# Group rows of edges addressed row by row per partition, statistics in another instruction form, and one gate spread by a matrix product

### What does this kernel compute?

```python
# layer 0: attention over edges
e = leaky_relu(sum_d(q[dst] * k[src]));  alpha = segment_softmax(e, dst)
rst = segment_sum(v[src] * alpha, dst) + h @ Wres.T
# layer 1
out = segment_sum((h @ W)[src] * (edge_attr @ edge_w), dst) + b
# layer 2 (own layer norms with weights, 8 heads of 16 features)
h = _layer_norm(h, ln1_g, ln1_b);  ft = h @ W_attn
agg = segment_sum(ft[src] * segment_softmax(sum_d(ft[src] * ft[dst]) / 4, dst), dst)
pm = segment_max(relu(h @ W_pool + b_pool)[src], dst)     # 0 where a node has no edge
gate = sigmoid((h @ W_gself + pm @ W_gneigh + b_gate) @ W_gr + b_gr)      # one number per head
h2 = (elu(agg) * gate) @ W_hr + b_hr + h
h2 = _layer_norm(h2, ln2_g, ln2_b);  out = elu(h2 @ W_si + b_si) + h2
# layer 3: normalised graph convolution with self loops
out = relu(segment_sum((h @ W)[row] * norm, col) + b)
```

### Which lines change?

A group's rows in the edge tables are now addressed with partition p holding rows 4p to 4p+3 (`(p w c)`) and no longer w x 128 + p (`(w p c)`), so that the four rows of a partition lie side by side in memory, 2 KB; the tables of indices follow (`edge_row`, `edge_at`). The raw edge attributes keep the old address (`attr_rows`). The small operations on mean and variance become scalar_tensor_tensor with a constant tile in place of tensor_scalar, and the negative mean is no longer written where the root is refined on DVE: the product `NB` there takes the mean itself. Where ScalarE makes the roots (layer 2's first pass), the eighth tile of each block is normalised on ScalarE as the others and not on GpSimd. In layer 2's second pass the gate is loaded as 8 rows of 512, spread to 128 partitions by one product with a 8 x 128 matrix of ones, and read from PSUM by DVE; its "+1" is applied once, in the softmax stage. The tables of begins of layer 1 and of both passes of layer 2 have new numbers, and in the tables' stage a few steps change places.

```diff
-                g.iota(edge_row[:, :], pattern=[[P, T]], base=N, channel_multiplier=1).then_inc(mapped, 1)
-                g.iota(edge_in[:, :], pattern=[[1, L]], base=N, channel_multiplier=L).then_inc(mapped, 1)
+                g.iota(edge_row[:, :], pattern=[[EG, groups], [1, EW]], base=N, channel_multiplier=EW).then_inc(mapped, 1)
+                g.iota(edge_in[:, :], pattern=[[1, L]], base=0, channel_multiplier=L).then_inc(mapped, 1)
...
+        def negative_mean(v, sm, st, tiles):
+
+            return v.scalar_tensor_tensor(out=sm[:, NMEAN, 0:tiles], in0=means(st), scalar=-1.0, in1=unit[:, 0:tiles],
+                                          op0=ALU.mult, op1=ALU.mult)
+
+        def variance(v, sm, st, tiles):
+
+            return v.scalar_tensor_tensor(out=sm[:, VAR, 0:tiles], in0=squares(st), scalar=1.0 / C, in1=eps[:, 0:tiles],
+                                          op0=ALU.mult, op1=ALU.add)
+
+        def scaled_eps(v, sm, st, tiles):
+
+            return v.scalar_tensor_tensor(out=sm[:, EPS2, 0:tiles], in0=squares(st), scalar=EPS / C,
+                                          in1=eps_sq[:, 0:tiles], op0=ALU.mult, op1=ALU.add)
+
...
             return t.rearrange("e c -> (e c)")[bass.ds(g * EG * width, EG * width)].rearrange(
+                "(p w c) -> p w c", w=EW, p=P)
+
+        def attr_rows(g):
+
+            return attr_e.rearrange("e c -> (e c)")[bass.ds(g * EG * 16, EG * 16)].rearrange(
                 "(w p c) -> p w c", w=EW, p=P)
...
-            v.tensor_tensor(sm[:, NB, :], sm[:, NMEAN, :], sm[:, RSTD, :], ALU.mult).then_inc(signal, 1)
+            v.scalar_tensor_tensor(out=sm[:, NB, :], in0=means(st), scalar=-1.0, in1=sm[:, RSTD, :], op0=ALU.mult,
+                                   op1=ALU.mult).then_inc(signal, 1)
...
+                self.tiles = W if roots_on_act else W - 1
...
                     ch.link(pair_stats(v, self.st[0][h], self.x0[h], W))
-                    negative_mean(self.st[0][h], sm)
-                    v.tensor_scalar(sm[:, VAR, :], squares(self.st[0][h]), 1.0 / C, EPS, ALU.mult, ALU.add
-                                    ).then_inc(self.var_ready[0], 1)
+                    if self.on_pool:
+                        negative_mean(v, sm, self.st[0][h], W)
...
-                    if not self.roots_on_act:
-                        inverse_root(g, self.root_link[k], at, sm, W, self.var_ready[k], self.rstd_ready[k])
+                    inverse_root(g, self.root_link[k], at, sm, W, self.var_ready[k], self.rstd_ready[k])
                     g.wait_ge(self.rstd_ready[k], at)
                     self.rows_free(g, i, h, k)
                     g.sem_inc(self.passed, 1)
                     g.tensor_scalar(dst[h % 2][:, W - 1, :], src[h][:, W - 1, :], sm[:, RSTD, W - 1:W],
                                     sm[:, NB, W - 1:W], ALU.mult, ALU.add).then_inc(self.last_ready[k], 1)
 
...
-                steps = {"O_ROOTH": lambda i, h: root(i, h, 0, self.nh, self.u),
-                         "O_ROOT3": lambda i, h: root(i, h, 1, self.n3, self.x3)}
+                steps = {}
+                if not self.roots_on_act:
+                    steps = {"O_ROOTH": lambda i, h: root(i, h, 0, self.nh, self.u),
+                             "O_ROOT3": lambda i, h: root(i, h, 1, self.n3, self.x3)}
...
-                    v.tensor_scalar(sm[:, VAR, :], squares(st), 1.0 / C, EPS, ALU.mult, ALU.add
-                                    ).then_inc(self.var_ready[k], 1)
+                    if not self.roots_on_act:
...
-                        act.activation(gate[:, :], gate[:, :], ACT.Tanh).then_inc(gate_ready, 1)
+                        act.activation(gate[:, :], gate[:, :], ACT.Tanh).then_inc(gate_link, 1)
+                        act.wait_ge(gate_link, 1)
+                        act.activation(gate[:, :], gate[:, :], ACT.Identity, bias=1.0).then_inc(gate_ready, 1)
...
-                    sp.dma_start(attr[h][:, :, :], group_rows(attr_e, g)).then_inc(loaded[h], 16)
+                    sp.dma_start(attr[h][:, :, :], attr_rows(g)).then_inc(loaded[h], 16)
...
-                    v.tensor_scalar(small[h][:, NMEAN, :], means(st[h]), -1.0, None, ALU.mult)
-                    v.tensor_scalar(small[h][:, VAR, :], squares(st[h]), 1.0 / C, EPS, ALU.mult, ALU.add
-                                    ).then_inc(var_ready, 1)
+                    variance(v, small[h], st[h], EW).then_inc(var_ready, 1)
...
-            gate = bufs("gate", [P, EG])
+            gate = bufs("gate", [8, EG])
...
-            AT = dict(LOAD=0.000, LOADG=0.627, LOADX=1.087, AGG=0.000, ELUX=0.256, ATT=1.439, HSUM=0.946, STATSH=2.514,
-                      ROOTH=1.691, NH=2.422, TH=2.000, YT=2.988, YZ=2.658, EZ=3.524, X3=4.812, ST1=7.990, STATS3=5.208,
-                      ROOT3=3.853, N3=6.049, ST2=7.990)
+            AT = dict(LOAD=0.000, LOADG=1.792, LOADX=1.279, AGG=0.000, ELUX=1.331, ATT=1.942, HSUM=1.409, STATSH=2.703,
+                      ROOTH=3.138, NH=2.681, TH=2.411, YT=3.341, YZ=3.203, EZ=3.709, X3=4.265, ST1=5.113, STATS3=4.773,
+                      ROOT3=5.909, N3=5.390, ST2=7.864, GATE=1.075)
...
-                    wait(sp, att_ready, g + 1 - U)
+                    wait(sp, gate_spread, g + 1 - U)
                     sp.sem_inc(sp_passed, 1)
-                    sp.dma_start(gate[h][:, :], by_head(gate_d, g)).then_inc(loaded_g[h], 16)
+                    sp.dma_start(gate[h][:, :], gate_d[:, bass.ds(g * EG, EG)]).then_inc(loaded_g[h], 16)
...
-                    act.wait_ge(loaded_g[h], 16 * (i + 1))
-                    act.activation(gate[h][:, :], gate[h][:, :], ACT.Identity, bias=1.0).then_inc(lift_ready, 1)
...
+                def spread_gate(i, h):
+                    at = i * U + h + 1
+                    pe.wait_ge(loaded_g[h], 16 * (i + 1))
+                    wait(pe, att_ready, at - 1)
+                    pe.matmul(bk(3), head8[:, :], gate[h][:, :], start=True, stop=True).then_inc(gate_spread, 1)
...
-                    v.wait_ge(lift_ready, at)
+                    v.wait_ge(gate_spread, at)
                     wait(v, h2_sum, at - U)
                     ch.link(v.scalar_tensor_tensor(out=att[h][:, :], in0=agg[h][:, :], scalar=1.0, in1=ex[h][:, :],
                                                    op0=ALU.add, op1=ALU.max))
-                    v.scalar_tensor_tensor(out=att[h][:, :], in0=att[h][:, :], scalar=-1.0, in1=gate[h][:, :],
+                    v.scalar_tensor_tensor(out=att[h][:, :], in0=att[h][:, :], scalar=-1.0, in1=bk(3),
                                            op0=ALU.add, op1=ALU.mult).then_inc(att_ready, 1)
 
...
-                    v.tensor_scalar(sm[:, NMEAN, :], means(st), -1.0, None, ALU.mult)
-                    v.tensor_scalar(sm[:, VAR, :], squares(st), 1.0 / C, EPS, ALU.mult, ALU.add).then_inc(signal, 1)
+                    negative_mean(v, sm, st, EW)
+                    variance(v, sm, st, EW).then_inc(signal, 1)
```

More of the change, by code:

```diff
@@ L158, in bass_gnn @@
         heads8 = sb("heads8", [P, 8])
+        head8 = sb("head8", [8, P])
         wg8 = sb("wg8", [P, 2, 8])
@@ L182, in bass_gnn @@
         half = sb("half", [P, 2 * EW])
+        eps = sb("eps", [P, 2 * EW])
+        eps_sq = sb("eps_sq", [P, 2 * EW])
+        unit = sb("unit", [P, 2 * EW])
         src_i = sb("src_i", [P, T], I32)
@@ L226, in bass_gnn @@
             edge_in = sb("edge_in", [P, L], I32, ctx)
+            in_tile = sb("in_tile", [P, L], I32, ctx)
+            tile_of = sb("tile_of", [P, L], I32, ctx)
             after = sb("after", [P, 1], F32, ctx)
@@ L319, in _ @@
                 act.preload_act_table_set("natural_log_exp_and_others")
[L320 to L323, removed]
                 act.wait_ge(count_ready, 1)
@@ L329, in _ @@
                 act.activation(guess2[:, :], guess[:, :], ACT.Square).then_inc(guessed, 1)
+                act.wait_ge(parts_ready, 1)
+                for k, dst in enumerate((bias3, biassi, biashr, bias1)):
+                    for j in range(3):
+                        act.dma_start(dst[j:j + 1, :], part[:, k, j, :]).then_inc(spread, 16)
                 act.wait_ge(spread, 16 * 12)
@@ L339, in _ @@
                 g.memset(half[:, :], -0.5).then_inc(pool_ok, 1)
-                g.wait_ge(pool_ok, 3)
+                g.memset(head8[:, :], 1.0).then_inc(pool_ok, 1)
+                g.memset(eps[:, :], EPS)
+                g.memset(eps_sq[:, :], EPS * EPS)
+                g.memset(unit[:, :], 1.0)
+                g.wait_ge(pool_ok, 4)
                 g.affine_select(out=ident[:, :], in_=ident[:, :], compare_op=ALU.not_equal, fill=1.0, base=0,
@@ L352, in in_head @@
                                     channel_multiplier=sign * mult).then_inc(pool_ok, 1)
-                in_head(heads, (-DH, 0, 1), 1, 4)
-                in_head(heads, (-DH, 0, 1), -1, 5)
+                in_head(heads, (-DH, 0, 1), 1, 5)
+                in_head(heads, (-DH, 0, 1), -1, 6)
+                in_head(head8, (DH, 1, -DH), 1, 7)
```

(57 more changed lines are left out.)

23 lines of the change are left out of this document (7 added, 16 removed).

### Where does the old version spend its time?

The page is one execution under the profiler, slowest core; times in us unless marked ns, Lnnn a source line. Parts: engine busy times, 40 slices in busy tenths (PEclk is TensorE's granted clock), DMA queues, the critical chain, the costliest instruction groups (busy, mean ns, idle before and its releaser), DMA issues. The chain is left out here.

```text
span 4162.4 us, 62182 instructions
## 1 busy us (share of the span) xinstructions
PE 2982.3 (72%) x15381; PEld 2033.7 (49%) x15381; DVE 3182.2 (76%) x7823; ACT 2675.8 (64%) x6241; POOL 2523.5 (61%) x2463
## 2 busy tenths in 40 slices
PE   3777772677875888888886999989973878633333
PEld 2444441455553566666664555555542666432332
DVE  5999996788997899999996877787766777533333
ACT  2988982577886688787776777787762766400000
POOL 3777770677774666666664655566630333477777
PEclk9999996788887889998997989999986998755555
DMA  3777773899886455555555556666654888643332
GB/s 106 251 245 240 246 246 111 236 258 260 284 279 236 124 190 194 185 198 189 180 193 170 189 197 202 200 225 201 204 178 146 248 241 243 182 122 120 113 121 80
DMA packets 588476, 815.08 MB, mean 196 GB/s; under 512 B 94711, under 2 KB 375400, under 8 KB 588328
## 3 DMA queue, kind: packets, MB, share of 16 engines
q1 hardware_dynamic: 528144, 724.07, 53.7%
q0 software_dynamic: 56448, 88.63, 7.8%
q10 hardware_dynamic: 3768, 1.08, 0.1%
HBM read 460.47 MB, written 356.25 MB: 196 GB/s over the span
## 5 line engine op out<-in xcount | busy, mean ns | idle before, releaser
L573 POOL DMA_INDIRECT l_xin<-t_n,l_index x588 | 656.0, 1116 | 204.3 <-issue 179.6
L573 POOL DMA_INDIRECT l_xin<-in_x_dram,l_index x392 | 452.4, 1154 | 177.4 <-issue 121.7
L2255 ACT ACTIVATE l_hT<-ps 128x1024 f32<-128x1024 f32 x49 | 50.2, 1024 | 483.8 <-PE ps L2270 483.8
L529 POOL TENSOR_TENSOR l2b_small<-l2b_small,half 128x4 f32<-128x4 f32 x98 | 116.1, 1184 | 353.9 <-DVE l2b_small L2153 353.9
L1488 POOL DMA_INDIRECT row_map<-edge_row,scat_i x196 | 206.4, 1053 | 173.3 <-POOLq L81 106.0
L573 POOL DMA_INDIRECT l_xin<-t_x,l_index x196 | 212.7, 1085 | 109.7 <-issue 60.4
L1493 POOL DMA_INDIRECT smap_i<-row_map,src_i x196 | 215.8, 1101 | 71.2 <-issue 65.6
L579 POOL DMA_INDIRECT out_dram<-l_res,l_index x196 | 205.1, 1046 | 65.8 <-issue 57.9
L529 POOL TENSOR_TENSOR l1n_small<-l1n_small,half 128x8 f32<-128x8 f32 x98 | 168.0, 1714 | 83.9 <-DVE l1n_small L1059 83.7
L2276 PE MATMUL ps<-w,l_total 128*128 128x128 f32 x392 | 101.7, 441 | 162.5 <-DVE l_total L2298 162.5
L2269 PE MATMUL ps<-ident,l_xin 128*128 128x128 f32 x196 | 84.4, 431 | 185.4 <-DMA l_xin<-t_n,l_index 185.4
(11 more groups left out here) (385 smaller groups left out, 10449.4 us busy)
## 6 DMA issues: line engine op xcount, KB each, us to landing
l0n_x<-in_x_dram SPq DMA_DIRECT2D x49, 512.0 KB, 5.4
hd_e<-l_hT SPq DMA_DIRECT2D x98, 256.0 KB, 5.0
t_x<-l0n_x SPq DMA_DIRECT2D x49, 512.0 KB, 6.0
t_n<-l0n_n SPq DMA_DIRECT2D x49, 512.0 KB, 6.4
l0m_x<-in_x_dram SPq DMA_DIRECT2D x49, 512.0 KB, 8.1
t_x<-l0m_x SPq DMA_DIRECT2D x49, 512.0 KB, 6.0
t_n<-l0m_n SPq DMA_DIRECT2D x49, 512.0 KB, 3.0
l1n_x<-t_x SPq DMA_DIRECT2D x49, 512.0 KB
```

The lines of the kernel that those rows point to most:

```text
L529: g.tensor_tensor(sm[:, RSTD, t], sm[:, VAR, t], half[:, t], ALU.pow).then_inc(link, 1)
L573: g.indirect_dma_start(out=dst[:, w, :], out_offset=None, in_=table, in_offset=bass.IndirectOffsetOnAxis(ap=index[:, w:w + 1], axis=0), bo ...
```

### How long did it take before?

| what | value |
| --- | --- |
| time, median of 3 executions | 4165.94 us (4152.17 to 4169.63) |
| the profiled execution: time, span | 4164.12 us, 4162.4 us |
| busy: PE (TensorE), DVE (VectorE), ACT (ScalarE), POOL (GpSimd) | 72%, 76%, 64%, 61% |
| mean granted TensorE clock | 0.829 |
| bytes moved by DMA | 815.08 MB, 196 GB/s |
| DMA packets in all; under 2 KB | 588,476; 375,400 |

### What did the forecast say?

DVE bounds layer 0's first pass and layer 1, transfers nearly both second passes, PE layer 2's first pass, GpSimd's indirect transfers layer 3. Savings 50 + 17 + 30 + 50 = 147 us, some taken off: 4,025 us, range 3,950 to 4,110.

### What happened to the run time?

Change in run time: -2.5%.

The changed kernel takes 4057.38 us (median of 4 executions, 4053.46 to 4065.79) against 4162.26 us before (4 executions beside it): a ratio of 0.9752, 95% interval 0.9725 to 0.9779, 105 us less. The forecast was 4,025 us with a range of 3,950 to 4,110.

A forecast was written before the change was run, and what follows sets the result against it.

The forecast's parts named there:

- the forecast's four terms: Layer 1 50 us, layer 0's first pass 17, its second pass 30, layer 2's second pass 50: 147 us saved.
- Layer 2's second pass, forecast 50 us: Layer 2's second pass: DVE waits 1.9 us a group for loads; smaller gate and larger packets save 1.0 us a group.
- The forecast counted the packets in: Layer 2's second pass: three other tiles a group get 2 KB packets, within its 50 us; packets should also help layer 0's.
- the 786 ns that the forecast took for such a product: Layer 2's second pass: PE gets a product like one of 786 ns, its busy time then near its limit.
- Layer 1, forecast 50 us: Layer 1: the first small operation, 1,081 ns, 53.0 us in all and mostly a wait, goes; 50 us counted.
- the assumption that no other operation inherits the wait: Layer 1: the next operation does not inherit the removed small operation's wait, so 50 us are saved.
- Layer 0's first pass, forecast 17 us for its negative means: Layer 0's first pass, bound by DVE: negative means of 17.0 us go from DVE's path.
- Layer 0's second pass, forecast 30 us: Layer 0's second pass, close to its transfers: larger packets and removed negative means together save 30 us.
- forecast as 15 us either way: Layer 2's first pass, which waits for PE: its new order could be worth 15 us either way.
- the time could end on the other side: Layer 1 and layer 2's first pass: new orders make PE wait, adding 7%, 121 us, for 4,190 us; slower 0.03.

### Why was the prediction right in its sum and wrong in several terms?

The time, 4,057 us, is 32 us above the forecast of 4,025 and inside its range, but by errors that cancel in part, which is luck: the forecast's four terms, 147 us in all, gave 111 us, one of them 24 us more than forecast and three of them 11, 19 and 30 us less; and one stage hides two large effects in a small one.

Layer 2's second pass, forecast 50 us, gave 74: here the mechanism was right, and this is the main cause of the gain. The stage was held by its loads: VectorE's wait for them fell from 105 to 25 us. With the gate alone loaded as a 256 KB tile again, its product gone and nothing else undone, the stage took 405 us instead of 363, so the gate's load is 42 of the 74 us; with the old order of steps as well 418, 13 us more (on another chip; the changed stage itself took 362 to 363 us on all three). The last 19 us to the 437 of before lie with ScalarE's lift of the gate (622 ns a group, before), the small operations and the packets, which no run parts. Inside the stage VectorE's wait for the loads was 94 us before, 76 us with the gate loaded and the old order, 61 us with the gate loaded and the new order and 14 us in the changed kernel, so that it fell at each step by about what the stage gained. The forecast counted the packets in, and these runs show no gain from them: with the rows addressed in 512-byte packets again, and the rest of the change in place, the stage took 361.7 us at the same 247 GB/s, the DMA share 0.80 instead of 0.73. The Trainium skill's page "DMA: Bandwidth & Descriptors", section "Specifications", puts the least size for line rate at 512 bytes; this pair of runs agrees as far as the time goes, in a stage where PE is busy 344 to 347 of some 362 us, while the share shows that the smaller packets do occupy the transfer engines longer. The price of the gate's product was wrong: the 786 ns that the forecast took for such a product are one of its two instructions per group, and the gate's product came as two of 670 ns, 57.8 us of busy time or 1.2 us a group. PE's busy time in the stage still rose only from 340 to 347 us, at a granted clock of 0.96 instead of 0.88, and PE is near its limit there now.

Layer 1, forecast 50 us, gave 20. The step that failed is the assumption that no other operation inherits the wait of the first small operation on an edge group's statistics, 1,081 ns a piece and 53.0 us in all. It was inherited: that operation is gone and the one in its place takes 216 ns, but the negative mean of the node blocks rose from 172 to 723 ns x 98, 70.9 us. The wait belongs to neither: each operation that took long starts while GpSimd runs a product of 128 x 1024 numbers, 2.4 us, and cannot end before it; the small ones end within 0.03 us of it. 46 of the 49 products held an operation up before, 47 after; what these operations took beyond the usual duration of the same operation adds up to 74 us before and 78 us after. With that product done by VectorE, in 1,224 ns, the long operations vanish and layer 1 takes 878 us instead of 903 to 912, of which 19 us are VectorE's busy time (806 instead of 825 us). The Trainium skill's page "SBUF — State Buffer", section "Who interferes with whom", names two kinds of VectorE operation that contend with GpSimd, one with two SBUF inputs beside a GpSimd instruction that reads SBUF, and one in a mode with two ports; whoever issues first then has the shared ports for its whole instruction, and the other blocks. The trace agrees: small operations of the old form and of the new one took 1.4 to 2.3 us beside the product, while VectorE's statistics operations ran beside it in their usual 0.42 us. The new form of the small operations has two SBUF inputs, and it did not avoid the wait. The 20 us that were gained are not VectorE's work: its busy time in layer 1 was 823 us before and 825 after, and what fell is its idle time, from 100 to 79 us. With the new small operations and the old order that idle time was 101 us, and with the new order 79 to 87 in five kernels, so it goes with the order; the time of the stage, 913 us with the old order and 903 to 912 with the new one, shows this less clearly.

Layer 0's first pass, forecast 17 us for its negative means, gave nothing (602.1 and 603.8 us). The term was mis-sized: it counts each negative mean at its full duration, but the next operation starts 0.08 us after it, while it still runs, as two lines of the kernel before show (start, duration):

```profile
303.46 0.17 DVE L807 TENSOR_SCALAR l0n_small<-l0n_st 128x8 f32<-128x8 f32 x1
303.54 0.16 DVE L817 TENSOR_SCALAR l0n_small<-l0n_st 128x8 f32<-128x8 f32 x1
```

98 times 0.08 us are 8 us, and VectorE's busy time in the stage fell by only 3.5 us, from 552.4 to 548.9. Besides, the forecast read VectorE, busy 98.4 of 104 us, as the only limit. GpSimd, at 82 of 104 us, may be one as well: its gathers follow each other with 0.30 us between the end of one and the start of the next, as these lines of the changed kernel show (start, duration, idle time before):

```profile
305.24 1.00 POOL L614 DMA_INDIRECT l_xin<-in_x_dram,l_index  x1 [0.30 <-DVE l_index L607]
306.54 1.00 POOL L614 DMA_INDIRECT l_xin<-in_x_dram,l_index  x1 [0.30 <-issue]
```

392 gathers of 1,150 ns and 0.30 us each are 568 of the stage's 604 us, and the change takes none away. No run took gathers away, so this second limit is read from the trace and not tested.

Layer 0's second pass, forecast 30 us, gave 19, of which VectorE's busy time is 7 (523 to 516 us). But the stage took 590 to 599 us in four kernels on one chip and 570 to 576 in three on two others, all with the same code or only other packets there, so its share is uncertain; nothing ties it to the packets. The tables' stage, which the forecast left out, gave 10 us, and it repeats at 50.5 to 51.5 us in every kernel with the new places of its steps.

Layer 2's first pass was forecast as 15 us either way and is 14 us longer; that is the difference of two effects five times as large. The eighth tile of each block, taken from GpSimd, frees the gathers behind it: with the old order of steps and nothing else undone the stage takes 782 us, 63 less than before, PE waits 4 instead of 51 us for gathered rows, and the granted clock, a mean of its two levels (1.2 and 2.4 GHz, 0.5 and 1.0 in the profile), is 0.98 instead of 0.91; with the tile back on GpSimd it is 850 us again, though the small operations are the new ones. The forecast said that the stage waits for PE, whose products stay, and left out that PE's own waits and its granted clock (0.91) were part of that time. The new order then costs 77 us of it, 859 instead of 782: PE waits for VectorE. That PE waits more with the new orders is the way by which the forecast said that the time could end on the other side, 7% on this stage and layer 1 together (some 1,730 us there, 1,769 by the trace); it came at 9.8% in this stage and not in layer 1; undoing this one table of begins brings the whole kernel to 3,989 us, 0.9589 of before (0.9555 to 0.9623).

### What carries over to other kernels?

A wait that shows as a long small operation can belong to what another engine runs beside it, and then it moves when that operation is removed or rewritten; look up what ends with it before counting it as a saving. Short operations that follow each other can overlap, so count what their start-to-start distance gives and not their duration. An engine that issues transfers can have little room left at 80% busy when time passes between one issue and the next, and an operation in its stream that waits for another engine holds back every transfer behind it. When an order of steps is changed together with the work, time each stage with the old order too: here one stage had gained 63 us from the work and lost 77 to the order.

### What was not expected of the hardware?

A 512-byte packet against a 2 KB one changed the DMA share (0.80 against 0.73) but not the rate (247 GB/s) nor the time (361.7 and 363.1 us) of layer 2's second pass, where PE was busy for most of it. In layer 2's first pass, full of products, PE's granted clock (a mean of the levels 0.5 and 1.0, 1.2 and 2.4 GHz) was 0.91 where PE waited 51 us for gathered rows and 0.98 where it waited 4; the busy time of the same 3,920 products fell from 762 to 717 us with it, and the stage shrank by 63 us, more than by the waits alone.
